# A four-layer graph network: fewer columns for gathered chunks, and each layer's last strip aggregated in two halves

**Profiler page.** One profiled execution on the slowest core, in us unless ns is written; L12 is line 12 of the kernel. 1 busy time (PEld: TensorE's weight loads), 2 busy tenths in 40 slices (PEclk: granted clock), 3 DMA queues, 4 the chain that ended last, 5 costly groups with the idle time before them and its releaser, 6 DMA issues.

```text
span 2118.9 us, 50610 instructions
## 1 busy us (share of the span) xinstructions
PE 1878.0 (89%) x21368; PEld 1680.3 (79%) x21368; DVE 924.9 (44%) x2430; ACT 466.9 (22%) x970; POOL 1357.3 (64%) x1406
## 2 busy tenths in 40 slices
PE   1013999999999989999999989999999899999997
PEld 1001999999999968898888879898898688889887
DVE  6885677777777512222222222222222233333334
ACT  3222555555555201000001000001000011111111
POOL 3403776767665077777777377777775477777773
PEclk8555999999999999999999999999999999999999
DMA  4523666666666256666665276566664466776673
GB/s 135 183 69 86 229 231 211 225 218 221 220 218 203 107 178 242 239 210 214 241 243 180 65 247 229 197 240 242 237 200 145 143 205 243 259 252 220 235 257 86
DMA packets 146319, 424.10 MB, mean 200 GB/s; under 512 B 37168, under 2 KB 93616, under 8 KB 138928
## 3 DMA queue, kind: packets, MB, share of 16 engines
q1 hardware_dynamic: 79344, 238.82, 30.5%
q0 software_dynamic: 66752, 182.02, 28.3%
HBM read 331.89 MB, written 88.83 MB: 199 GB/s over the span
## 4 chain that ended last, share of the span: by engine, by line
PE 72%; DMA 13%; POOL 3%; issue 2%; DVE 1%; ACT 1%; SPq 0%; DVEq 0%
PE f_ps_agg L1085 50%; DMA f_msg<-h_dram,chunk_src 12%; PE f_ps_proj L1046 9%; PE f_ps_gather L1064 7%; PE f_ps_build L1015 4%; POOL f_msg L1166 3%; PE f_ps_root L1025 2%; ACT f_a L1118 1%; DMA f_deg_dram<-deg 0%; DMA h_dram<-hp 0%; DMA f_deg_n<-f_deg_dram 0%; DVE f_y L1238 0%; DVE f_y L1232 0%; DVE f_y L1245 0%; DVE f_res L1262 0%
## 5 line engine op out<-in xcount | busy, mean ns | idle before, releaser
L1166 POOL DMA_INDIRECT f_msg<-h_dram,chunk_src x1364 | 1315.3, 964 | 674.6 <-issue 345.5
L1085 PE MATMUL f_ps_agg<-f_a,hp 128*128 128x256 f16 x11760 | 1544.2, 273 | 0.6 <-ACT f_a L1118 0.6
L1085 PEld LDWEIGHTS f_ps_agg<-f_a,hp 128*128 128x128 f16 x11760 | 1051.8, 98 | 101.3 <-ACT f_a L1118 1.0
L1064 PE MATMUL f_ps_gather<-f_hot_dst,f_msg 128*128 128x64 f16 x5456 | 385.7, 193 | 47.7 <-DMA f_msg<-h_dram,chunk_src 45.0
L1064 PEld LDWEIGHTS f_ps_gather<-f_hot_dst,f_msg 128*128 128x128 f16 x5456 | 337.1, 97 | 86.9 <-issue 56.1
L1232 DVE SCALAR_TENSOR_TENSOR f_y<-f_ps_proj,f_c_sum,vec 128x256 f32<-128x256 f32 x196 | 94.6, 483 | 600.1 <-PE f_ps_proj L1046 599.3
L1118 ACT ACTIVATE f_a<-f_ps_build 128x392 f16<-128x392 f32 x480 | 237.1, 497 | 259.1 <-PE f_ps_build L1015 248.0
L1148 ACT ACTIVATE f_root_t<-f_ps_root 128x512 f16<-128x512 f32 x196 | 116.5, 595 | 548.7 <-PE f_ps_root L1025 529.3
L1015 PE MATMUL f_ps_build<-f_hot_key,f_hot_lo 128*128 128x196 f16 x960 | 197.5, 257 | 24.5 <-DVE f_hot_lo L1187 20.4
L1206 DVE SCALAR_TENSOR_TENSOR f_sums_t<-f_ps_agg,f_sums_t 128x512 f16<-128x512 f32 x60 | 41.5, 692 | 284.9 <-ACT f_sums_t L1125 284.9
L1046 PE MATMUL f_ps_proj<-f_w,f_root_t 128*128 128x256 f16 x1176 | 160.4, 273 | 0.0
(11 more groups left out here) (116 smaller groups left out, 784.1 us busy)
## 6 DMA issues: line engine op xcount, KB each, us to landing
f_a<-f_a_dram SPq DMA_DIRECT2D x39, 3136.0 KB, 12.2
f_a_dram<-f_a SPq DMA_DIRECT2D x15, 3136.0 KB
f_msg<-h_dram,chunk_src POOLq DMA_INDIRECT x1364
h_dram<-hp SPq DMA_DIRECT2D x147, 128.0 KB
hp<-in_x_dram SPq DMA_DIRECT2D x7, 896.0 KB, 5.6
h_dram<-hp SPq DMA_DIRECT2D x7, 896.0 KB
f_res<-in_x_dram SPq DMA_DIRECT2D x49, 128.0 KB
f_x_dram<-f_res SPq DMA_DIRECT2D x49, 128.0 KB
```

Of the source, the lines that this page charges most:

```text
L1064: done = nc.tensor.matmul(self.ps_gather[:, unit % 2, k, base:base + CW], self.msg[:, m % MSG, part * D + k * P:part * D + (k + 1) * P], s ...
L1085: done = nc.tensor.matmul(self.ps_agg[:, b, k, :], self.hp[:, layer % 2, tile, part, k * P:(k + 1) * P], self.a_sb[:, slot, tile, :], star ...
L1166: pool.indirect_dma_start(out=self.msg[:, m % MSG, :], out_offset=None, in_=self.h_dram[layer], in_offset=bass.IndirectOffsetOnAxis(ap=sh. ...
```

**Old kernel.**

| | us |
|---|---|
| median of 3 runs | 2122.5 |
| the profiled execution, and its span | 2120.67, 2118.9 |
| PE busy | 1878.0 (89%) |
| POOL busy | 1357.3 (64%) |
| DVE busy, ACT busy | 924.9 (44%), 466.9 (22%) |
| POOL idle before a gather: "issue"; PE's chunk matmuls; the store of h | 345.5 (886 times); 200.8 (475); 128.4 (3) |
| PE idle before a chunk's matmuls, until the gathered rows came | 45.0 (34 times) |

**Computes.**

```python
def _sage_conv(x, src, dst, Wl, bl, Wr, num_nodes):
    msg = x[src]
    agg = segment_sum(msg, dst, num_segments=num_nodes)
    deg = segment_sum(ones(src.shape[0]), dst, num_segments=num_nodes)
    mean = agg / maximum(deg, 1.0)[:, None]
    return einsum('nd,od->no', mean, Wl) + bl + einsum('nd,od->no', x, Wr)

# layer 0: h = relu(layernorm(x) * gamma + beta); x = layernorm(x + sage(h; W_l, b_l, W_r))
# layers 1, 2, 3: h = relu(sage(x; 1)); h = relu(sage(h; 2)); h = sage(h; 3); x = layernorm(x + h)
```

**Patch.** Gathered chunks use windows of 26 to 56 columns instead of 64, one width for each batch of four chunks, both in the one-hot list and in the matmuls; the check that every edge falls in its chunk's window uses these widths too. In the last strip of each layer, the 256 columns are summed as two halves of 128, the first half over all 49 tiles and then the second, two tiles of a half in each step. The second half uses a PSUM bank of the count matrix's building. The jobs of the last tiles move: all but one are projected inside the last strip, the last one 4 steps after it; before, three stood after it, the last 16 or, in the layers with a norm, 25 steps after it. Chunks begin at step 24 instead of 30 in layers 1 to 3, and their pace is slightly quicker. A job's steps on DVE are drawn together into groups, and its loads and stores stand fewer steps later.

```diff
+def reach(c):
+    p = CHUNK_UNIT[c]
+    nodes = (c + 1 - UNIT_FIRST[p]) * P * NODES / EDGES
+    if p == NU - 1 and nodes > 80:
+        return 56
+    return min(2 * int(6 + 5.5 * (16 * nodes) ** 0.5 * NODES / EDGES), CW)
+BATCH_WIDTH = [max(reach(c) for c in range(b * HB, min(CH, (b + 1) * HB))) for b in range(-(-CH // HB))]
+CHUNK_WIDTH = [BATCH_WIDTH[c // HB] for c in range(CH)]
+CHUNK_BASE = [min(max((2 * (c - UNIT_FIRST[p]) + 1) * P * NODES // EDGES // 2 - CHUNK_WIDTH[c] // 2, 0),
+                  len(UNIT_TILES[p]) * P - CHUNK_WIDTH[c]) for c, p in enumerate(CHUNK_UNIT)]
...
-CLOSING = (4, 10, 16)
-CLOSING_NORM = (5, 15, 25)
-GATHER_FROM = (6, 30, 30, 30)
-GATHER_PACE = (2.0, 2.05, 2.05, 2.05)
-TURN_LEAD, ROOT_LEAD, Y_LAG, SQRT_LAG, RES_LEAD = 8, 5, 3, 8, 16
+CLOSING = (5, 13, 21, 29, 36, 43, STRIP_STEPS + 4)
+HALF_STEP = STRIP_STEPS // 2
+GATHER_FROM = (6, 24, 24, 24)
+GATHER_PACE = (1.95, 2.04, 2.04, 2.04)
+TURN_LEAD, ROOT_LEAD, Y_LAG, SQRT_LAG, RES_LEAD = 6, 4, 3, 5, 16
...
+def strip_parts(q):
+    return q + q // NS
...
             for u in range(2):
-                lag = closing[u] if s == NS - 1 else SLOT_FIRST + u * SLOT_APART
+                lag = SLOT_FIRST + u * SLOT_APART
+                if s == NS - 2:
+                    lag = CLOSING[u]
+                if s == NS - 1:
+                    lag = (CLOSING[4], CLOSING[6])[u] - STRIP_STEPS
...
-        slots.append(end + closing[2])
+        slots += [closing + CLOSING[2], closing + CLOSING[3], closing + CLOSING[5]]
         for p, tiles in enumerate(UNIT_TILES):
-            ready = chunk_step(layer, UNIT_FIRST[p] + UNIT_CHUNKS[p] - 1) + 6
+            out = max(chunk_step(layer, UNIT_FIRST[p] + UNIT_CHUNKS[p] - 1), jobs[-1].project_at if p else 0) + 1
+            UNIT_OUT[out] = layer * NU + p
+            ready = out + 4
...
+    def half_sums(self, q, half):
+        if half:
+            return self.ps_build[:, 0].rearrange("p (k n) -> p k n", k=KH)[:, :, 0:P]
+        return self.ps_agg[:, q % 2, :, 0:P]
...
-            base = CHUNK_BASE[c]
+            base, width = CHUNK_BASE[c], CHUNK_WIDTH[c]
             for k in range(KH):
                 for part in range(2):
                     done = nc.tensor.matmul(
-                        self.ps_gather[:, unit % 2, k, base:base + CW],
+                        self.ps_gather[:, unit % 2, k, base:base + width],
                         self.msg[:, m % MSG, part * D + k * P:part * D + (k + 1) * P],
-                        self.hot_dst[:, batch % HD, c % HB // IN, :, c % IN],
+                        self.hot_dst[:, batch % HD, c % HB // IN, 0:width, c % IN],
...
+        def aggregate_half(q, half, h, tile):
...
+            for k in range(KH):
+                for part in range(2):
+                    done = nc.tensor.matmul(
+                        self.half_sums(q, half)[:, k, :],
+                        self.hp[:, layer % 2, tile, part, k * P:(k + 1) * P],
+                        self.a_sb[:, slot, tile, half * P:(half + 1) * P], start=(h == 0 and k == 0 and part == 0),
+                        stop=(h == NT - 1 and part == 1), skip_group_check=True)
...
-            if layer < LAYERS:
+            if layer < LAYERS and s < NS - 1:
                 aggregate(q, h, tile_order(layer, s)[h])
+            if layer < LAYERS and s == NS - 1:
+                for item in (2 * h, 2 * h + 1):
+                    aggregate_half(q, item // NT, item % NT, item % NT)
...
+        def half_strip_sums(q, half):
+            if half:
+                act.wait_ge(self.agg_done, q + 1)
+            else:
+                act.wait_ge(self.half_done, q // NS + 1)
+                act.wait_ge(self.proj_done, STRIP_DONE[q - 1])
+            nc.scalar.activation(self.sums_t[:, 0, :, half * P:(half + 1) * P], self.half_sums(q, half), ACT.Copy,
+                                 scale=SCALE_SUMS).then_inc(self.sums_hi, 1)
...
+        def half_strip_rest(q, half):
+            dve.wait_ge(self.sums_hi, strip_parts(q) + half + 1)
+            nc.vector.scalar_tensor_tensor(out=self.sums_t[:, 1, :, half * P:(half + 1) * P],
+                                           in0=self.half_sums(q, half), scalar=SCALE_SUMS,
+                                           in1=self.sums_t[:, 0, :, half * P:(half + 1) * P], op0=ALU.mult,
+                                           op1=ALU.subtract).then_inc(self.sums_lo, 1)
...
-            steps = [neighbours, own]
-            if norm:
-                steps += [residual, statistics, variance, None, None, deviation, normed]
-            if layer < LAYERS - 1:
-                steps += [first_part, second_part]
-            return steps
+            def begin():
+                neighbours()
+                own()
+            def spread():
+                residual()
+                statistics()
+                variance()
+            def scaled():
+                deviation()
+                normed()
+            def pieces():
+                first_part()
+                second_part()
+            steps = [begin, spread, None, scaled] if norm else [begin]
+            return steps + ([pieces] if layer < LAYERS - 1 else [])
...
-            job = job_at(step - Y_LAG - 9)
+            job = job_at(step - Y_LAG - 4)
...
-            for lag, norm in ((Y_LAG + 11, True), (Y_LAG + 4, False)):
+            for lag, norm in ((Y_LAG + 5, True), (Y_LAG + 2, False)):
```

More of the change, by code:

```diff
@@ L38 @@
 CHUNK_UNIT = [p for p in range(NU) for _ in range(UNIT_CHUNKS[p])]
-CHUNK_BASE = [min(max((c - UNIT_FIRST[p]) * P * NODES // EDGES - CW // 2 + 4, 0), len(UNIT_TILES[p]) * P - CW)
-              for c, p in enumerate(CHUNK_UNIT)]
+def reach(c):
[4 more added lines that the diff above has]
+    return min(2 * int(6 + 5.5 * (16 * nodes) ** 0.5 * NODES / EDGES), CW)
+HB = 4
+BATCH_WIDTH = [max(reach(c) for c in range(b * HB, min(CH, (b + 1) * HB))) for b in range(-(-CH // HB))]
+CHUNK_WIDTH = [BATCH_WIDTH[c // HB] for c in range(CH)]
+CHUNK_BASE = [min(max((2 * (c - UNIT_FIRST[p]) + 1) * P * NODES // EDGES // 2 - CHUNK_WIDTH[c] // 2, 0),
+                  len(UNIT_TILES[p]) * P - CHUNK_WIDTH[c]) for c, p in enumerate(CHUNK_UNIT)]
 PAST = (max(UNIT_CHUNKS) + 1) * P
@@ L45 @@
 W_BATCH = 4
-HB = 4
 IN = 2
@@ L316, in find_windows @@
     below = mem.sb("w_below", [GP, 2, ET])
-    plan_t = mem.sb("w_plan", [GP, 3, GC + CC])
+    plan_t = mem.sb("w_plan", [GP, 4, GC + CC])
     row_f = mem.sb("w_row_f", [GP, GC + CC])
@@ L497, in _ @@
             dve.wait_ge(chunks_ready, 1)
-            link(nc.vector.tensor_scalar(inside[:], chunk_dst[:], float(CW), None, ALU.is_lt))
+            link(nc.vector.tensor_tensor(inside[:], chunk_dst[:], wide(plan_t[:, 3, GC:GC + CC], CC), ALU.is_lt))
             link(nc.vector.scalar_tensor_tensor(out=inside[:], in0=chunk_dst[:], scalar=0.0, in1=inside[:],
@@ L862, in loads_before, with s_at @@
     return (layer - 1) * len(range(2 + i % 2, NS, 2)) + i // 2
+def s_at(q):
+    return q % NS
+def strip_parts(q):
+    return q + q // NS
+UNIT_OUT = {}
 def plan_jobs():
@@ L868, in plan_jobs @@
     for layer in range(LAYERS):
-        end = (layer + 1) * LAYER_STEPS
-        closing = CLOSING_NORM if layer in NORM_LAYERS else CLOSING
+        closing = (layer + 1) * LAYER_STEPS - STRIP_STEPS
         slots = []
         for s in range(NS):
+            q = layer * NS + s
             after = layer * LAYER_STEPS + (s + 1) * STRIP_STEPS
             for u in range(2):
-                lag = closing[u] if s == NS - 1 else SLOT_FIRST + u * SLOT_APART
-                jobs.append(Job(after + lag, layer, 2 * strip_of(layer * NS + s) + u, u, layer * NS + s, None))
-            if s < NS - 1:
+                lag = SLOT_FIRST + u * SLOT_APART
[3 more added lines that the diff above has]
+                    lag = (CLOSING[4], CLOSING[6])[u] - STRIP_STEPS
+                jobs.append(Job(after + lag, layer, 2 * strip_of(q) + u, u, q, None))
+            if s < NS - 2:
                 slots += [after + SLOT_FIRST + u * SLOT_APART for u in (2, 3)]
-        slots.append(end + closing[2])
+        slots += [closing + CLOSING[2], closing + CLOSING[3], closing + CLOSING[5]]
         for p, tiles in enumerate(UNIT_TILES):
-            ready = chunk_step(layer, UNIT_FIRST[p] + UNIT_CHUNKS[p] - 1) + 6
+            out = max(chunk_step(layer, UNIT_FIRST[p] + UNIT_CHUNKS[p] - 1), jobs[-1].project_at if p else 0) + 1
+            UNIT_OUT[out] = layer * NU + p
+            ready = out + 4
             for u, tile in enumerate(tiles):
@@ L911 @@
 CHUNKS_AT = [chunks_at(step) for step in range(LAST_STEP)]
-UNIT_ENDS = {chunk_step(layer, UNIT_FIRST[p] + UNIT_CHUNKS[p] - 1): layer * NU + p
-             for layer in range(LAYERS) for p in range(NU)}
 BATCHES_AT = {}
@@ L979, in __init__ @@
         self.agg_done = sem("f_agg_done")
+        self.half_done = sem("f_half_done")
         self.msg_in = [sem(f"f_msg_in{i}") for i in range(MSG)]
@@ L1034, in project @@
             if job.unit is None:
```

(55 more changed lines are left out.)

**Effect.** Slower: a run takes 0.6% more time than it did.

The changed kernel takes 2133.68 us in the median of four runs (2132.31 to 2135.62), the kernel before 2121.61 us (2117.14 to 2125.58). The ratio is 1.006 with a 95% interval of 1.0045 to 1.0075: slower by 12 us, where 33 us less were forecast.

What follows compares the result with a forecast made beforehand. The prediction took POOL's gathers to bound layers 1 to 3 and PE's matrix building to pace layer 0. Savings of 5 (narrow chunks) + 12 + 12 (boundaries) + 4 (end) = 33 us gave 2089 us, range 2074 to 2104 us.

Steps and rivals of the forecast that it cites:

- Drawing a job's steps on DVE together costs nothing: DVE's job steps: the sum held no cost for grouping them; blocking DVE was named only as a way to end slower.
- The risk: DVE blocked by grouped steps: 0.7 us in each of 98 jobs, 69 us back, 2158 us; slower had chance 0.03.
- Layers 1 to 3 are bound by POOL's gathers: Layers 1 to 3: 341 chunks at 1.25 us need 426 us on POOL; only boundary gaps and the end can shrink.
- Narrow chunks save 5 us, in layer 0 alone: Layer 0, where PE sets the pace: 1364 matmuls at about 42 columns save at most 12 us, taken as 5.
- The boundaries give 24 us and the end 4: Between layers: 12 us after layer 0, 6 us at each of two later boundaries; at the end 6 us less 2.
- PE was to keep closer behind POOL: Later boundaries: with 18 steps instead of 8 behind the last chunk, PE follows POOL closer, giving back about 2 us.
- Half strips cost nothing worth counting: Last strip of each layer: summing in two halves adds no cost worth counting, since as many columns are streamed.

**Why the prediction was wrong.**

The kernel got 12 us slower, 2133.68 us against 2121.61, where 2089 us were forecast. The main cause is in layer 0: the change draws each job's steps on DVE together into four groups within five steps, and DVE then hands PE its one-hot lists too late. PE waited 41 times for them, 20.0 us in all, where it had waited 0.8 us. With single steps put back in layer 0 alone the changed kernel took 2109.08 us, 24.6 us less, and PE's waits fell to 2.1 us; with the grouping alone the old kernel took 2142.4 us, against 2122.45 us for the old kernel beside it, 20.0 us more.

- **Drawing a job's steps on DVE together costs nothing: wrong, and the step that failed most.** The sum had no term for it. That the drawn-together steps might block DVE was named as a risk, and a slower kernel was given a chance of 0.03. Nothing had shown that DVE had room: before the change it was busy for 388 of 540 us in layer 0 (190 to 730 us), and a one-hot list can be made only one batch ahead, since its ring holds two. The risk was also sized by the wrong thing, 0.7 us of waiting for ACT in each of 98 jobs: DVE's waits for ACT's square root in layer 0 were 23.3 us before and 20.5 us after. The cost came from how densely the work stands: more than 2 us of other work stood between two pairs of one-hot lists 29 times in layer 0 where it had been 9 times, and with the groups kept, but set 3 or 4 steps apart, the kernel took 2109.53 us, as fast as with single steps. In layer 3, where PE needs no lists of the matrix, the grouping costs nothing clear: with the grouping alone the trace takes 457.8 us from POOL's first gather of that layer to the end, before 457.4. The square root and the stores of a job moved together with its steps in every run, so their own share stays open. The Trainium skill, in "TensorE: Matmul & The Clock Gate", section "Architectural detail: the array is 16× 32×32, not 1× 128×128", has DVE as a strict FIFO; the trace agrees: the lists for which PE waited at 520.10 us start at 519.09 us, only when the job steps ahead of them in the program are through.
- **Layers 1 to 3 are bound by POOL's gathers: right.** 340 intervals took 427.5 us in layer 2 after and 428.2 us before, and PE waited for gathered rows in both (54.6 us in all after, 45.0 before).
- **Narrow chunks save 5 us, in layer 0 alone: mis-sized.** With narrow chunks alone the kernel took 2110.69 us, 11.8 us less than before. In the changed kernel with single steps in layer 0, narrow chunks took 2109.08 us and wide ones 2116.86, 7.8 us apart. Four matmuls of a chunk delay the next by 0.10 us instead of 0.12. From the first matmul of layer 0's second strip to that of its last strip it was 461.0 us before (241.5 to 702.5) and 455.9 us with them (240.0 to 695.9), 5.1 us less, as forecast. In that trace 1.5 us more were won before the second strip, and some 6 us in layers 1 and 2 with their boundaries. Of these, 2.1 us are most likely scatter: in the trace before, POOL's start of layer 3 came 6.0 us after the last projection, and 3.9 us at the other boundary and with narrow chunks. Where the rest comes from was not settled.
- **The boundaries give 24 us and the end 4: the term of the sum that was mis-sized most.** At the later boundaries 8 us were to leave the stretch after a layer's end and only 2 us to come back for the ten more steps behind the last chunk, because PE was to keep closer behind POOL. At the boundary of layers 2 and 3 the stretch did shrink: from the next layer's first matmul to POOL's first gather it is 7.1 us (1666.06 to 1673.16) instead of about 17.5. But the closing jobs did not vanish: they moved in front of the layer's end, and two of them stand there behind the last chunk. From the end of POOL's last gather to the layer's end it is now 20.5 us (1645.58 to 1666.06) instead of about 13. And PE did not keep closer: its last chunk came 9.3 us after POOL's last gather instead of 7.5, and in layer 3 12.6 us instead of 8.0. The net gain was 3.1 us at this boundary, 2 us of it most likely no gain but a late start of POOL in the one trace before, and 1.1 us at the boundary of layers 1 and 2 (28.36 to 27.31 us). The end behind the last gather became 3.1 us longer (29.7 to 32.8 us) instead of 4 us shorter. With the chunks begun seven steps later in layers 1 to 3, the changed kernel took 2126.3 us, 7.4 us less; in the traces the gaps ahead of layers 2 and 3 shrank by 0.8 and 3.4 us and the end by 6.1 us. What stands behind the last chunk is on the path. With wide chunks and layer 0's spaced jobs one step at a time, so that little but the closings, chunk places and leads was left of the change, the kernel took 2116.86 us, 3 to 5 us less than before instead of 28. In its trace POOL starts layer 1 5.6 us sooner, where 12 us were forecast.
- **Half strips cost nothing worth counting: not contradicted.** In PE's timeline 16 matmuls of 128 columns took 0.90 us (1665.16 to 1666.06 us), and 8 of 256 columns take 0.87 us. They were not tried apart.

The parts by the medians: grouping alone +20.0, narrow chunks alone -11.8, and closings with chunk places and leads -4.8 us make +3.4 us, and the change measured +12.1 us. Measured inside the change the grouping costs 24.6 us, which leaves some 4 us for the parts acting on each other and for the scatter of the medians.

**What to carry to other kernels.**

Work moved onto an in-order engine is to be counted per interval between the things that another engine needs from it, not by its mean busy share: DVE was busy for 72% of layer 0 and could run only one batch ahead, and a burst of four groups cost 20 us and more, while the same groups set further apart took no longer than single steps. When a serial engine (here POOL, 341 x 1.25 us per layer) bounds a stage, only the gap between its last piece and its next first piece can shrink; a job moved from behind the barrier to ahead of it, but still behind the last piece, stays on the path, and one moved ahead of the last piece can hold back the engine that has to consume it. Ask for each moved job where it lands in that gap.

**What the runs showed of the hardware.**

The cost of a chunk's matmuls on PE stops falling well above the narrowest width. In the timeline of PE after, four matmuls of 26 columns:

```profile
815.38 0.25 PE L1101 MATMUL f_ps_gather<-f_hot_dst,f_msg 128*128 128x26 f16 x4
815.48 1.03 PE L1122 MATMUL f_ps_agg<-f_a,hp 128*128 128x256 f16 x8
```

The next matmul starts 0.10 us after the first of the four, as it does with 48 columns (353.43 to 353.53 us) and with 56 (1654.85 to 1654.95 us), while 64 columns took 0.12 us in the kernel before. Averaged over each trace it is 103 ns for four matmuls of 26 or of 48 columns, 107 ns at 56 and 120 ns at 64. At 2.4 GHz (granted clock 1.00) 26 columns would be 11 ns, and each matmul took some 25. The Trainium skill, in "TensorE: Matmul & The Clock Gate", section "Wait — 56ns, not 53.3ns?", states a floor of about 25 ns between starts of matmuls however few their columns; the trace agrees. A matmul of 64 columns took about 4 ns more than one of 26, and the columns below 48 bought nothing on PE.
